# Four graph layers: the s2 row from turns of a values column, and the weight setup as steps of the schedule

**Trace summary.** The page is one execution under the profiler, slowest core; times in us unless marked ns, Lnnn a source line. Parts: engine busy times, 40 slices in busy tenths (PEclk is TensorE's granted clock), DMA queues, the critical chain, the costliest instruction groups (busy, mean ns, idle before and its releaser), DMA issues. The chain is left out here.

```text
span 1311.4 us, 22710 instructions
## 1 busy us (share of the span) xinstructions
PE 1188.7 (91%) x7732; PEld 1040.7 (79%) x7732; DVE 989.5 (75%) x2600; ACT 794.3 (61%) x1141; POOL 490.7 (37%) x254
## 2 busy tenths in 40 slices
PE   2899989999989999999989998999989999978677
PEld 1688878878878988988768988888768888866567
DVE  4986587986678998867668998977667899654665
ACT  0666565766456887763447787774446788733347
POOL 5810012970011599951100299881100099000000
PEclk9899989999999999999989999999999999989788
DMA  7100300100330011000123001000030000000000
GB/s 252 71 1 1 127 3 1 31 3 3 126 127 3 2 33 33 1 1 1 45 85 129 1 17 49 2 1 1 1 128 1 2 17 25 9 1 0 1 0 17
DMA packets 30224, 44.53 MB, mean 34 GB/s; under 512 B 3360, under 2 KB 21920, under 8 KB 30112
## 3 DMA queue, kind: packets, MB, share of 16 engines
q1 hardware_dynamic: 27984, 42.54, 9.0%
q10 hardware_dynamic: 2128, 0.53, 0.2%
HBM read 38.87 MB, written 4.19 MB: 33 GB/s over the span
## 5 line engine op out<-in xcount | busy, mean ns | idle before, releaser
L601 PE MATMUL psum<-vals,turned 128*128 128x129 f32 x3072 | 402.8, 276 | 7.6 <-ACT turned L708 4.0
L601 PEld LDWEIGHTS psum<-vals,turned 128*128 128x128 f32 x3072 | 373.8, 192 | 17.3 <-issue 4.5
L879 DVE CUSTOM_DVE_ANT_0 scores<-psum,mask 128x1024 f32<-128x1024 f32 x192 | 232.5, 1217 | 38.4 <-PE psum L590 13.7
L590 PE MATMUL psum<-ident,scores 128*128 128x128 f32 x1536 | 223.4, 278 | 26.2 <-ACT scores L702 21.6
L1000 POOL TENSOR_SCALAR rstd<-mean_var 128x4 f32<-128x4 f32 x64 | 13.2, 207 | 591.1 <-DVE mean_var L812 568.3
L1008 POOL TENSOR_SCALAR mask<-adj_in 128x1024 bf16<-128x1024 int32 x56 | 205.4, 3669 | 61.2 <-DVE top L879 42.1
L702 ACT ACTIVATE scores<-scores,shift_by 128x1024 f32<-128x1024 f32 x192 | 217.1, 1145 | 15.7 <-DVE shift_by L889 10.2
L708 ACT ACTIVATE turned<-psum 128x512 f32<-128x512 f32 x275 | 159.2, 592 | 99.2 <-PE psum L590 96.0
L590 PEld LDWEIGHTS psum<-ident,scores 128*128 128x128 f32 x1536 | 182.1, 143 | 39.7 <-ACT scores L702 12.9
L1013 POOL TENSOR_SCALAR edges<-adj_in 128x1024 fp32r<-128x1024 int32 x51 | 187.1, 3690 | 0.6
L695 ACT ACTIVATE scores<-scores,s_col 128x1024 f32<-128x1024 f32 x128 | 146.3, 1148 | 36.2 <-DVE top L879 22.1
(11 more groups left out here) (140 smaller groups left out, 1999.4 us busy)
## 6 DMA issues: line engine op xcount, KB each, us to landing
adj_in<-in_adj SPq DMA_DIRECT2D x32, 1024.0 KB, 9.1
xs<-in_x SPq DMA_DIRECT2D x16, 256.0 KB, 2.9
out_x<-h_nat SPq DMA_DIRECT2D x16, 256.0 KB, 2.6
raw_w_ih<-in_L_gnn_w_ih ACTq DMA_DIRECT2D x1, 192.0 KB, 4.3
raw_w_hh<-in_L_gnn_w_hh SPq DMA_DIRECT2D x1, 192.0 KB, 4.6
raw_weight<-in_L_gnn_weight SPq DMA_DIRECT2D x1, 192.0 KB, 4.9
raw_W<-in_L_gnn_W ACTq DMA_DIRECT2D x1, 64.0 KB, 2.8
raw_a<-in_L_gnn_a ACTq DMA_DIRECT2D x1, 64.0 KB, 3.4
```

Of the source, the lines that this page charges most:

```text
L590: m = pe.transpose(tile_of(to, i), tile_of(scores_of(k, L, t), h * TH + i), ident[:])
L601: m = pe.matmul(acc(k, L, t), tile_of(turned_of(k, L, t), i), vals[k][:, i, :], start=t % 2 == 0 and i == 0, stop=i == T - 1, skip_group_c ...
L879: dve.tensor_tensor_reduce(scores_of(k, L, t), logit.rearrange("p b n -> p (b n)"), mask[k][:, t, :], 1.0, LOWEST, ALU.add, ALU.max, top[k ...
```

**Timings so far.**

| | before |
|---|---|
| median of 3 runs, us | 1311.03 |
| the profiled execution's own time, us | 1313.26 |
| its span, us | 1311.4 |
| granted TensorE clock, mean | 0.968 |
| TensorE busy, us | 1188.7 |
| VectorE busy, us | 989.5 |
| ScalarE busy, us | 794.3 |
| GpSimd busy, us | 490.7 |

**Computes.**

```python
h = relu(layernorm(x)); x = x + L0(h, adj)   # softmax(leaky(Ax' + Ay + (h a12) h^T), masked) @ feat
h = relu(layernorm(x)); x = x + L1(h, adj)   # 3 x: aggr = A^T (h W_i); h = GRU(aggr, h)
h = relu(layernorm(x)); x = x + L2(h, adj)
h = relu(layernorm(x)); x = x + L3(h, adj)

# L2; L3 is alike, with leaky_relu of e, biases, and W_w, ai, aj in place of W, a
Wh = h @ W
e = (Wh @ a1)[:, :, None] + (Wh @ a2)[:, None, :]
attention = softmax(where(adj > 0, e, -9e15), axis=-1)
return elu(attention @ Wh)
```

**Patch.** The weights of the values get a further column (CW = D + 2), so that the values carry s1 and s2 of each node. The s2 row is then eight PE turns of that column, repeated 128 times. The setup's products and copies become steps of the same schedule, the loads are split into two groups with a semaphore each, the raw weights move from the second adjacency slot into other buffers, two adjacency chunks of graph 0 are issued ahead of the weights, and some assumed costs and step dependencies are altered.

```diff
-        w_vals = sb("w_vals", [P, 3, VW])
+        w_vals = sb("w_vals", [P, 3, CW])
-        v_s2 = sb("v_s2", [P, 2, P])
...
             def s2(k, L):
                 take(k, L, "s2")
                 to = pair_of(k, L, "s2")
-                for h in range(H):
-                    pe.wait_ge(*made("hT", k, L, h))
-                    m = pe.matmul(to[:, h, :], v_s2[:, ATT[L] - 1, :], half_of(extra[k], h), start=True, stop=True)
+                for g, r in enumerate(GROUPS):
+                    pe.wait_ge(*made("vals_out", k, L, g))
+                    for t in r:
+                        m = pe.transpose(tile_of(to[:, t // TH, :], t % TH), vals[k][:, t, VW:CW].broadcast_to([P, P]), ident[:])
...
-            pe.wait_ge(loaded_w, 16 * N_LOADS)
-            tr(0, raw["W0"][:]).then_inc(*setup_pe.done("W0T"))
...
-            pe.wait_ge(*weights.at("all"))
+            def setup(what, i=None):
+                if what == "W0T":
+                    pe.wait_ge(loaded_a, 16 * len(loads_a))
+                elif what in ("W3", "W2T", "w_hh", "w_ih", "weight"):
+                    pe.wait_ge(loaded_b, 16 * len(loads_b))
+                take("setup", *name)
...
             def do_vals(k, L, g):
+                if k < 2 and g == 0:
+                    pe.wait_ge(loaded_b, 16 * len(loads_b))
+                    for what in (("v0",) if L == "att0" else ("v23", "W3")):
+                        pe.wait_ge(*made("setup_out", what))
...
             def q_hi(k, h):
+                if k < 2:
+                    act.wait_ge(*made("setup_out", "v0"))
+                    act.wait_ge(*made("setup_out", "v23"))
...
-            dve.wait_ge(loaded_w, 16 * N_LOADS)
-            dve.engine_nop().then_inc(*weights.done("all"))
-            dve.wait_ge(*weights.last())
...
             def load_adj(k, c):
-                if k == 1 and c == 0:
-                    sp.wait_ge(*weights.at("all"))
...
-            "rstd": {"POOL": 2.0}, "s2": {"PE": 1.75}, "best": {"DVE": 1.26}
+            "rstd": {"POOL": 1.4}, "s2": {"PE": 0.9}, "best": {"DVE": 1.18}
...
-            free = {"PE": 27.0, "DVE": 27.0, "ACT": 10.0, "POOL": 3.0, "SP": 4.0}
+            free = {"PE": 3.0, "DVE": 1.0, "ACT": 9.0, "POOL": 3.0, "SP": 0.7}
...
+        EARLY = [("load_x", 0, h) for h in range(H)] + [("load_adj", 0, c) for c in range(2)]
```

More of the change, by code:

```diff
@@ L72, in build @@
         scores = sb("scores", [P, SCORES, N])
-        gru_hn = [sb(f"gru_hn{k}", [P, N]) for k in SLOTS] * PAIRS
+        gru_hn_at = (nc.sbuf_base + 31) // 32 * 32
+        sb("gru_hn_place", [P, 2 * N + 8])
+        gru_hn = [nc.alloc_sbuf_tensor_at(f"gru_hn{k}", [P, N], F32, offset=gru_hn_at + 4 * N * k) for k in SLOTS] * PAIRS
         turned = sb("turned", [P, 2, N])
@@ L137, in build @@
         ident_ready = steps("ident_ready")
-        weights = steps("weights_ready")
-        setup_pe = steps("setup_products")
-        loaded_w = sem("loaded_w")
+        loaded_a, loaded_b = sem("loaded_a"), sem("loaded_b")
         x_in = [[sem(f"x_in{k}_{h}") for h in range(H)] for k in SLOTS] * PAIRS
@@ L252, in list_attention_steps @@
             for g, r in enumerate(GROUPS):
-                step("vals", k, L, g, after=[("hT", k, L, h) for h in sorted({t // TH for t in r})], takes=("bank", (k, L, "vals", g), 1), until=[("vals_out", k, L, g)])
+                weights = [("setup_out", "v0")] if L == "att0" else [("setup_out", "v23"), ("setup_out", "W3")]
+                step("vals", k, L, g, after=[("hT", k, L, h) for h in sorted({t // TH for t in r})] + weights, takes=("bank", (k, L, "vals", g), 1), until=[("vals_out", k, L, g)])
                 step("vals_out", k, L, g, after=[("vals", k, L, g)])
@@ L263, in list_attention_steps @@
             else:
-                step("s2", k, L, after=[("hT", k, L, h) for h in range(H)], takes=("bank", (k, L, "s2"), 2), until=[("best", k, L, t) for t in range(T)])
+                step("s2", k, L, after=[("vals_out", k, L, g) for g in range(len(GROUPS))], takes=("bank", (k, L, "s2"), 2), until=[("best", k, L, t) for t in range(T)])
             for t in range(T):
@@ L307, in list_gru_steps @@
                         if g < 3:
-                            step("gate_out", k, l, h, g, after=[("gate", k, l, h, g)] + [("gather", k, l, i, PARTS - 1) for i in range(H)])
+                            step("gate_out", k, l, h, g, after=[("gate", k, l, h, g)] + [("gather", k, l, i, PARTS - 1) for i in range(H)]
+                                 + [("setup_out", "wg_in", i) for i in range(GRU_LAYERS)])
                     step("r_n", k, l, h, after=[("gate_out", k, l, h, 0), ("gate_out", k, l, h, 2)])
@@ L323, in list_gru_steps, with list_setup_steps, product @@
                         step("x_gru", k, h, after=[("back", k, l, h)])
+        def list_setup_steps():
+            def product(*name, after=()):
+                step("setup", *name, after=list(after), takes=("bank", ("setup", *name), 1), until=[("setup_out", *name)])
+                step("setup_out", *name, after=[("setup", *name)])
+            step("setup_out", "bias", after=[])
+            product("W0T")
+            product("a12W", after=[("setup_out", "W0T")])
+            product("g0", after=[("setup_out", "a12W")])
+            product("v0", after=[("setup_out", "W0T")])
+            product("W3")
+            product("W2T")
+            product("v23", after=[("setup_out", "W2T"), ("setup_out", "bias")])
+            for g in range(3):
+                product("w_hh", g)
+                product("w_ih", g)
+            for l in range(GRU_LAYERS):
+                product("weight", l)
+                product("wg_in", l, after=[("setup_out", "weight", l)] + [("setup_out", "w_ih", g) for g in range(3)])
+        list_setup_steps()
         for k in range(GRAPHS):
             list_steps(k)
+        LANDED = {("setup", "W0T"): 5.5, ("load_adj", 0, 0): 2.5, ("load_adj", 0, 2): 8.0}
+        LANDED |= {name: 13.0 for name in needs if name[0].startswith("setup") and name[1] in ("bias", "W3", "W2T", "w_hh", "w_ih", "weight")}
+        EARLY = [("load_x", 0, h) for h in range(H)] + [("load_adj", 0, c) for c in range(2)]
         def order_of_work():
             def cost(name):
+                if name[0] == "setup":
+                    return {"PE": {"wg_in": 1.4, "v23": 1.0, "v0": 0.4, "a12W": 0.4, "g0": 0.4}.get(name[1], 0.2)}
+                if name[0] == "setup_out":
+                    return {"DVE": {"wg_in": 1.1, "v23": 0.7, "bias": 0.8, "w_hh": 0.6, "g0": 0.6}.get(name[1], 0.3)}
                 if name[0] in ("mask", "edges") and name[1] >= 2:
@@ L354, in order_of_work @@
                 ahead[name] = far + min(c.values()) + LANDING.get(name[0], 0.1)
-            rank = {name: ahead[name] + (HEAD_START if name[1] % 2 == 0 else 0.0) for name in needs}
-            free = {"PE": 27.0, "DVE": 27.0, "ACT": 10.0, "POOL": 3.0, "SP": 4.0}
+            rank = {name: ahead[name] + (HEAD_START if name[0].startswith("setup") or name[1] % 2 == 0 else 0.0) for name in needs}
+            free = {"PE": 3.0, "DVE": 1.0, "ACT": 9.0, "POOL": 3.0, "SP": 0.7}
             units = {"bank": [0.0] * 8, "scores": [0.0] * SCORES, "turned": [0.0] * 2}
@@ L390, in order_of_work @@
                     for e, c in cost(name).items():
-                        at = max([space, free[e]] + [end[n] + (LATENCY[engine_of[n]] if engine_of[n] != e else 0.04) for n in needs[name]])
+                        at = max([space, free[e], LANDED.get(name, 0.0)] + [end[n] + (LATENCY[engine_of[n]] if engine_of[n] != e else 0.04) for n in needs[name]])
                         options.append((at + c, at, e, c))
@@ L478, in _ @@
             pe.wait_ge(*ident_ready.at("ident"))
-            pe.wait_ge(loaded_w, 16 * N_LOADS)
-            def tr(b, src):
-                return pe.transpose(bank(b)[:, 0:P], src, ident[:])
-            tr(0, raw["W0"][:]).then_inc(*setup_pe.done("W0T"))
[L485 to L506, removed]
-            pe.wait_ge(*weights.at("copies3"))
-            pe.matmul(bank(5)[:, 0:P], raw["a12WT"][:], raw["W0T"][:], start=True, stop=True).then_inc(*setup_pe.done("g0"))
-            pe.wait_ge(*weights.at("all"))
             last_reader = {}
@@ L527, in three @@
                 return pe.matmul(to, a_lo, b_hi, start=False, stop=stop, skip_group_check=not group)
+            def setup(what, i=None):
+                name = (what,) if i is None else (what, i)
+                if what == "W0T":
[3 more added lines that the diff above has]
+                take("setup", *name)
+                to = bank_of("setup", *name)
+                if what in ("W0T", "W3", "W2T"):
+                    m = pe.transpose(to[:, 0:P], raw[what[:2]][:], ident[:])
+                if what in ("w_hh", "w_ih", "weight"):
+                    m = pe.transpose(to[:, 0:P], raw[what][:, i, :], ident[:])
+                if what == "a12W":
+                    pe.wait_ge(*made("setup_out", "W0T"))
```

(122 more changed lines are left out.)

85 lines of the change are left out of this document (42 added, 43 removed).

**Forecast.** TensorE was taken to bound the middle of the kernel, at 90% or more in most slices but two tenths in the first. 1311 - 17 (head) - 9 (row) + 2 (chain) = 1287 us; likeliest 1286, range 1270 to 1301.

**After the run.** The kernel now needs 0.59% less time.

The changed kernel takes 1304.23 us (median of 8 runs, 1300.40 to 1306.53) against 1311.20 us before (8 runs): a ratio of 0.9941, 95% interval 0.9930 to 0.9951. That is 7 us less, where 25 were forecast.

What follows compares the result with a forecast made beforehand.

Steps and rivals of the forecast that it cites:

- the head: Kernel start, before graph 0's first values product: layernorm needs only x and runs while weights land; 17 us less.
- a longer chain: Start of layers 2 and 3: the row follows the values' copy; about 1 us a layer in the tail, 2 us back.
- The first values product starts near 17 to 20 us: Head, graph 0: first values product starts near 17 to 20 us instead of 36.44, second weight batch landing at 15 to 20.
- I take 17 us off the end: Kernel end: 17 us less, as all later work moves with the earlier start while TensorE is saturated.
- among work that has other waits: Head: some of the setup's products, about 9 us of TensorE, must still run, among work that has other waits.
- All later work moves with the start: After the head: while TensorE is saturated, later work shifts with the start, giving 17 us off the end.
- 0.55 us less a row, about 9 us: Each of 16 s2 rows: eight turns at 145 ns, 1.16 us, replace four passes at 430 ns, 1.7 us.
- While another graph fills TensorE that is hidden; 2 us back: Layers 2 and 3: the row's wait for the values' copy is hidden except in the tail, about 1 us a layer.
- the strongest way to a slower kernel: All queues reordered, second weight batch past 25 us, tail 10 us or more longer: 1317 us; chance of slower 0.04.

**Why the forecast was right in direction and too large.**

The forecast was 1286 us, 25 less than before: 17 less for the earlier start (the head), 9 less for the cheaper s2 row, and 2 back for a longer chain. The main cause of the outcome: the first graph's values products start 18.7 us earlier, but only 4.2 us of that are left at the first masked maximum, because weight products that nothing needs yet, and on VectorE masks and edges too, stand ahead of it in the engines' queues. The second cause is that the s2 row, cheaper as an instruction, now waits for the copied values. With the row put back as it was, and the new setup, loads and assumed costs kept, the kernel took 1306.81 us, 5.1 less than before, where 17 were forecast for the head. The row brings some 2 us more (1304.23, 7.0 less than before), where 7 were forecast. With the row's part alone in the kernel before it took 1316.76 us, 5.0 more. So most of the gain comes without the row, and the two parts do not add, since each time the schedule is made anew.

- **"The first values product starts near 17 to 20 us": right.** It starts at 17.75 in place of 36.44, and what it waited for last was the second batch of weights.
- **"I take 17 us off the end": wrong, by the size of the head's term.** The step that failed was to take the lead at the first product as the lead of the attention. The forecast knew that about 9 us of setup products remained, and put them "among work that has other waits". The schedule put the graph network's twelve products, with one for layer 3, ahead of the first logits in TensorE's queue. Eight of the thirteen ran between 30.67 us, when the operands of the logits were made, and 41.88, when the logits started; their copies and splits stood on VectorE, behind masks and edges, ahead of the first maximum. VectorE, which the forecast had not priced, was busy for 12.54 of the 13 us from 30.7 to 43.7. With those products planned for after 60 us and the edges on GpSimd, the first maximum came at 32.72 in place of 43.69, and the kernel took 1284.67 us. Of these 20 us about 8 were already there at the first store; the rest came later, with the remade order. What the late products, the moved edges and the order are worth each was not told apart.
- The page "Trainium Architecture — The Big Picture" of the Trainium skill (Inside one NeuronCore) says that each engine has its own instruction stream and that they meet only through semaphores. The trace agrees: the first logits, whose operands were made by 30.67 us, stood in TensorE's stream behind weight products that waited for VectorE, and started at 41.88, released by the split of one of these products on VectorE.
- **"All later work moves with the start": right for a held order.** Ten more microseconds of products ahead of the first maximum made the kernel 8 to 9 us slower than the change. The lead does not melt in slack. In another order it does not decide alone: with the assumed costs of before put back in the change, the first maximum started only 1.4 us earlier than in the kernel before (46.5 against 47.89), and the kernel was 13 us faster than it.
- **"0.55 us less a row, about 9 us": the instruction's part was undersized.** A row's slot on TensorE fell from 1.81 to 0.87 us. A turn was put at 145 ns, the mean of the attention weights' turns, and takes 109 in a row of eight; a pass of the products was put at 430 ns, a figure that no row shows, and took 453. With the products put back in the changed kernel's order, behind the same wait, it took 1315.37 us, about 11 more.
- **"While another graph fills TensorE that is hidden; 2 us back": wrong, and the largest error of the row.** The products needed only the turned activations and went out ahead of the values; the turns need the copied values. In the kernel before, with the order of every engine otherwise held, making the row wait for the copies while it was still made of products cost 30 us (1341.76 us), and with turns 13 us were left (1325.99). With the turns TensorE was idle for 18 us more than before over the whole span, and 8.4 us of the loss were there before the tail began. The chain at a layer's start runs through the first maximum. At the start looked at it came 1.5 us later, and TensorE then idled for 2 us although another graph was in work: that graph's turned weights stood in ScalarE's fixed order behind a step of the late layer.
- **The order as a term: missing from the sum.** It was named only as the strongest way to a slower kernel. The assumed costs of before, put back in the change, gave 1298.37 us, 6 less, with the same work. The change's lead over the kernel before fell from 11.0 us at the first store to 4.4 at the third and was 5.7 at the twelfth; with the old costs it was 8.4 at the first and 14.8 at the third. That the order between 250 and 470 us takes those microseconds is read from the traces; no run changed that stretch alone.

**What to carry to other kernels.**

Price a head by the engine that is full up to the first step of the steady loop, not by when its first product starts, and keep setup that is needed late out of the in-order queues until the loop has begun. A cheaper instruction that needs a later operand must be priced with the chain it moves: ask which step waits for it, and what the queue does meanwhile. Where a list scheduler fixes the order, each altered cost deals the order anew; time one part of a change in a held order as well, or some 6 to 8 us of order will be read as its effect.

**What the runs showed of the hardware that was not expected.**

Eight turns of 128 columns took 0.87 us on TensorE at a granted clock of 1.00, 0.11 us each (172.65 to 173.52 in the changed kernel), though the record of one is 273 ns: records of neighbours overlap, and the slot to the next instruction is the price. The page "TensorE: Matmul & The Clock Gate" of the Trainium skill (Part 4: PE-mode transpose) gives about 275 ns for a 128x128 bf16 turn in a kernel's context. The trace agrees with it as the length of a record (273 ns, the median for these f32 turns), not as the cost in a row of eight.

Idle time in the head cost twice in one run. With the graph network's weight products planned for after 60 us and the edges on GpSimd, TensorE stood idle for 2.75 us before its first logits, after a stretch at a granted clock of 1.00 (25.0 to 26.9 us). These windows show the stretch with the logits and the one behind, with the columns of the windows above; the third figure from the end is the clock:

```profile
29.60:34.80 5.20, 5.14 (x12) 4.11 (x13) 2.72 (x6) 0.76 (x1) 5.20 (x2) 0.50 0.78 309
35.20:38.00 2.80, 2.80 (x12) 1.99 (x12) 2.70 (x6) 2.58 (x3) 2.80 (x2) 0.99 0.00 0
```

The granted clock is 0.50 (the lower level, 1.2 GHz) for the first twelve passes and 0.99 (2.4 GHz) for the next. Passes start 0.43 us apart in the first (5.20 / 12) and 0.23 in the second (2.80 / 12): the twelve passes lost some 2.4 us to the clock, an estimate from these two spacings.
